# Seen rows by block, narrower compressed products, moved loads, and the last two tiles in two groups

## Chip, cores and metric

The kernel runs on the 8 cores of one Trainium2 chip. Cores 2b and 2b+1 work on sequence b of four: both compute the whole first attention and its dense layer, and each computes one half of the rows in the second attention and the last dense layer. The metric is the device time of the slowest core, in microseconds (us), median of the runs shown.

## What is computed

Four sequences of 1024 tokens with 256 channels go through four residual layers; `norm` is a layer norm without weights.

```
x = x + attn_a(norm(x)) ; x = x + ffn(norm(x)) ; x = x + attn_b(norm(x)) ; x = x + ffn(norm(x))

attn_a: 8 key heads, 4 query heads each, 8 channels per head; blocks of 16 tokens, windows of 64
  ck, cv = [mem ; relu((block + pos) @ cw1 + cb1) @ cw2 + cb2]     # memory slot, then 64 blocks
  csim   = q @ ck.T * scale, -1e30 where the block does not end before the query
  c_out  = softmax(csim) @ cv
  imp    = softmax([-1000 ; mean of csim[..., 1:] over the 4 query heads])[..., 1:]
  sel    = top_k(imp, 8), kept where imp > 1e-10
  f_out  = softmax(rq @ rk.T over the chosen blocks and, causally, the own block) @ v
  s_out  = softmax(rq @ rk.T over this and the previous window, causally) @ v
  out    = (g0 * c_out + g1 * f_out + g2 * s_out) @ w_out,  g = sigmoid(x @ w_gate + b_gate)
ffn: square(relu(h @ ternary(w_fc).T)) @ ternary(w_proj).T
```

## The kernel before

The program is a row of blocks with a barrier at each end: `project_a`, `attention_a`, `dense_stage` for the last two token tiles of 128, `project_b`, `attention_b`, `dense_stage` for the core's own four tiles.

**project_a** normalises the rows and computes queries, keys, values and gates. Queries and keys are split into three bf16 parts that add up to the f32 value, written to DRAM (`qd` by `write_queries`, L345; `kd`) and read back as stacked operands. It also builds the compressed keys (`cks`, copied to rows 0 to 47 of `A_Kc` at L363) and the compressed values, whose copy POOL issues at L639. SP issues all other DMAs in program order on one queue, and each wait holds back all that stands behind it.

**attention_a** works in 8 rounds: round r treats query tiles 2T and 2T+1 (T = r // 2, 256 tokens) for four of the eight key heads, the slots. A round has two parts. First maxima, the shift of each softmax: for each slot, compressed scores (`comp`, two calls of 16 products, and `imp`, 32 products, the sum over query heads), window scores (`win`, four calls), and fine scores (`fine`, 6 calls in rounds 0 and 1, 16 in 2 and 3, 32 later). PE fills one of two PSUM pairs and DVE reduces it. From `imp` DVE selects: exponential on ACT, sum, the eight largest of each row (`top0` to `top7`), threshold, and `match_replace` (`rep0` to `rep7`), then `sel`, a bias that POOL completes (`select`, L1436). PE transposes bias and maxima (`turn bias`, `turn max1`, `turn max2`), ACT copies them out, and SP loads them as extra rows of the queries (`bias_rows`, `comp_max_rows`, `max_rows`). Second, for each slot a step of 6 + 4T score banks: PE multiplies, ACT takes the exponential (L1195), POOL clears triangles, PE multiplies with the values.

A mask is part of a product. Rows 48 to 111 of the operands hold it: in `A_Qc` one row per block with 0 or -2^60 for each query (`qc_rows`, loaded by `load_seen`, 512 KB for each of 8 rounds), in `A_Kc` the unit matrix (`kc_rows`). All 64 columns (63 blocks, the memory slot last) are computed in every round, also those of blocks behind the query.

**The order** is a table. `make_plan` (L715) gives each piece of work a time counted in score banks: step n has its scores from `STEP_AT[n]` on, and the maxima of round r+1 and the compressed maxima and selection of round r+2 are spread over round r by `round_work` (L681), whose costs share out the space. Sorted by time, the table is walked by PE, ACT, DVE and POOL, each taking its own entries:

```python
    comps = [(1.25, "comp", w, 0), (1.25, "comp", w, 1), (1.5, "imp", w, 0)] if w < ROUNDS else []
    if r <= 0:
        return wins[:2] + comps + wins[2:] + fine
    return wins[:2] + comps + fine[:half] + wins[2:] + fine[half:]
```

Ahead of the scores, at negative times, stand all maxima of round 0 and the compressed maxima and selection of round 1. Each engine is in order, so a wait holds back all later entries of its engine.

**SP in attention_a** issues the loads of rounds 0 to 2, then in round r those of later rounds: window keys of r+2, seen rows and compressed queries of r+3, in round 0 also the ternary weights and all later weights (`load_weights`, 13 DMAs), and, once the values of two steps are done, the queries of r+2.

**dense_stage** (L1705) treats groups of PER = 2 tiles: transpose attention rows, project with `w_out`, add, layer norm, transpose, hidden products (`wfc`), relu, square, `wproj` products, add. With the last two tiles it has one group.

## Time and profile before

| | us |
|---|---|
| median of 3 runs | 835.33 (835.14 to 836.38) |
| the profiled execution | 834.82 |
| its span, slowest core (3) | 833.1 |
| spans of the 8 cores | 824.9 to 833.1 |

| busy on core 3 | us | share |
|---|---|---|
| PE (TensorE matmul) | 637.3 | 76% |
| DVE (VectorE) | 477.3 | 57% |
| ACT (ScalarE) | 377.1 | 45% |
| POOL (GpSimd) | 158.5 | 19% |

PEld is TensorE's weight load, SP the engine whose queue issues the DMAs. L985 means line 985 of the kernel above. A wait is idle time of an engine just before an instruction, with what ended it. PEclk is the granted TensorE clock as a share of full speed: 1.00 is 2.4 GHz, 0.50 is 1.2 GHz, and what lies between is a mean over a stretch. The shares of the whole span mix stages with different limits, so the stretches are read one by one.

### The profile page before, as it was taken

How to read it: one execution, taken by the hardware profiler on the slowest of the kernel's cores; microseconds unless marked ns; L12 is line 12 of the kernel's file. 1: busy time of each engine (PE TensorE's matmuls, PEld its weight loads, DVE VectorE, ACT ScalarE, POOL GpSimd, SP SyncE). 2: the span in 40 equal slices, each digit the busy share in tenths (PEclk: the TensorE clock that was granted, in tenths of full speed). 3: DMA queues.
4: the chain of work that ended last, by engine and by line, in shares of the span. 5: the costliest groups of instructions: out<-in, count | busy, mean ns of one | idle time of the engine just before them, and what ended most of it. 6: DMA issues, size and time to landing. Idle time of an engine off the chain costs nothing. (4 is left out here: it accounts for less than half of the span.)

```text
span 833.1 us, 19417 instructions; the slowest of 8 cores (824.9 to 833.1 us)
## 1 busy us (share of the span) xinstructions
PE 637.3 (76%) x6432; PEld 358.7 (43%) x6432; DVE 477.3 (57%) x933; ACT 377.1 (45%) x712; POOL 158.5 (19%) x413
## 2 busy tenths in 40 slices
PE   2962534487679989999899998895634789998767
PEld 2532423354445645556444443452522354453246
DVE  3574843577767588866988772100272877773042
ACT  1232002263365455654666677765132046666611
POOL 0053001222334322332223212323000000000000
PEclk9985556887899999999999999998777789999979
DMA  7588448415252232520220100001902201100000
GB/s 175 128 164 189 104 72 155 118 24 85 36 81 45 30 63 37 89 35 3 46 35 7 30 2 4 2 2 16 173 1 83 62 13 37 53 2 2 1 0 26
DMA packets 54258, 46.45 MB, mean 56 GB/s; under 512 B 11919, under 2 KB 49431, under 8 KB 53523
## 3 DMA queue, kind: packets, MB, share of 16 engines
q1 hardware_dynamic: 54099, 45.18, 27.5%
q8 instruction: 56, 0.92, 0.5%
q14 instruction: 39, 0.32, 0.2%
q0 software_dynamic: 64, 0.03, 0.0%
HBM read 32.86 MB, written 5.77 MB: 46 GB/s over the span
## 5 line engine op out<-in xcount | busy, mean ns | idle before, releaser
L1195 ACT ACTIVATE A_probs<-A_psum 128x512 f32<-128x512 f32 x384 | 215.0, 598 | 151.9 <-PE A_psum L985 149.4
L1282 DVE TENSOR_REDUCE A_max<-A_psum 128x1 f32<-128x768 f32 (+6 forms) x172 | 175.7, 1043 | 46.8 <-PE A_psum L985 46.3
L985 PE MATMUL A_psum<-A_Q,A_K 114*128 114x512 bf16 x288 | 100.0, 387 | 10.8 <-ACT A_probs L1195 9.4
L985 PE MATMUL A_psum<-A_K,A_Q 112*128 112x512 bf16 (+3 forms) x384 | 96.2, 343 | 14.5 <-DVE A_max L1282 11.6
L2486 DVE TENSOR_REDUCE B_max<-B_psum 128x1 f32<-128x512 f32 x128 | 81.0, 684 | 22.6 <-PE B_psum L2334 21.8
L2468 ACT ACTIVATE B_probs<-B_psum 128x512 f32<-128x512 f32 x128 | 72.0, 596 | 43.8 <-PE B_psum L2334 43.3
L985 PE MATMUL A_psum<-A_probs,Vf 128*32 128x256 f32 (+1 forms) x1280 | 79.9, 367 | 2.8 <-ACT A_probs L1195 1.2
L1433 POOL TENSOR_SCALAR_AFFINE_SELECT A_probs<-A_probs 128x256 f32<-128x256 f32 (+1 forms) x96 | 47.6, 498 | 148.3 <-ACT A_probs L1195 125.8
L1269 DVE TENSOR_REDUCE A_max<-A_psum 128x8 f32<-128x1024 f32 x32 | 38.7, 1222 | 34.6 <-PE A_psum L985 33.8
L2334 PE MATMUL B_psum<-B_Kb,B_Q 128*128 128x512 bf16 (+3 forms) x128 | 45.9, 358 | 14.3 <-PEq L1979 11.0
L985 PEld LDWEIGHTS A_psum<-A_K,A_Q 112*128 112x128 bf16 x384 | 30.5, 101 | 51.7 <-issue 40.5
L985 PEld LDWEIGHTS A_psum<-A_probs,Vf 128*32 128x32 f32 x1280 | 35.0, 110 | 38.6 <-issue 25.8
L2334 PE MATMUL B_psum<-B_Q,B_Kb 128*128 128x512 bf16 (+3 forms) x128 | 42.3, 338 | 6.1 <-ACT B_probs L2468 5.1
L985 PE MATMUL A_psum<-A_Kc,A_Qc 112*128 112x64 bf16 x512 | 23.9, 212 | 28.8 <-PEq L295 15.9
L985 PE MATMUL A_psum<-A_causal_q,A_identb 128*128 128x128 bf16 (+2 forms) x216 | 45.0, 244 | 0.0
L985 PE MATMUL A_psum<-A_KW,A_Q 112*64 112x128 bf16 x512 | 26.0, 260 | 21.7 <-DMA A_Q<-qd 12.7
L985 PEld LDWEIGHTS A_psum<-A_Q,A_K 114*128 114x128 bf16 x288 | 25.1, 98 | 38.5 <-issue 30.0
L2334 PE MATMUL B_psum<-B_corners,B_identb 128*128 128x32 bf16 x256 | 36.8, 182 | 0.0
L2391 PE MATMUL B_psum<-B_probs,B_V 128*32 128x512 f32 x256 | 34.1, 604 | 3.4 <-ACT B_probs L2468 3.4
L985 PEld LDWEIGHTS A_psum<-A_Kc,A_Qc 112*128 112x128 bf16 x512 | 22.0, 111 | 32.5 <-issue 31.6
L1362 DVE RECIPROCAL A_weights<-A_out_rows 128x24 f32<-128x24 f32 x32 | 9.4, 294 | 45.4 <-ACT A_out_rows L1214 45.4
L985 PEld LDWEIGHTS A_psum<-A_KW,A_Q 112*64 112x64 bf16 x512 | 20.8, 133 | 28.3 <-issue 28.1
(293 smaller groups left out, 1002.7 us busy)
## 6 DMA issues: line engine op xcount, KB each, us to landing
A_Qc<-in_qc_rows SPq DMA_DIRECT2D x8, 512.0 KB
A_Q<-A_biasT SPq DMA_DIRECT2D x32, 128.0 KB, 4.7
qd<-p_split SPq DMA_DIRECT2D x8, 384.0 KB, 5.6
A_Q<-qd SPq DMA_DIRECT2D x16, 192.0 KB
B_Dk<-in_b_dk SPq DMA_DIRECT2D x8, 384.0 KB
A_Q<-qd SPq DMA_DIRECT2D x16, 128.0 KB
A_Qc<-qd SPq DMA_DIRECT2D x8, 192.0 KB
A_KW<-A_K SPq DMA_DIRECT2D x12, 120.0 KB, 4.8
```

Of the source, the lines that this page charges most:

```text
L985: return nc.tensor.matmul(out, stationary, moving, start=start, stop=True, skip_group_check=True)
L1195: nc.scalar.activation(probs[:, e % NP, :], src, ACT.Exp, scale=SCALE_A).then_inc(s_ar, 1)
L1269: op = nc.vector.reduce_max(mx[:, 0, i].rearrange("p g t -> p t g"), src.rearrange("p (t g k) -> p t g k", t=2, g=GA), AX)
L1282: op = nc.vector.reduce_max(dst, src, AX)
L1362: nc.vector.reciprocal(orc[:, n % 2], och[:, n % 2, :, :, DA]).then_inc(s_rcp, 1)
L1433: nc.gpsimd.affine_select(part, part, pattern=[[0, g], [1, P]], base=0, channel_multiplier=-1, compare_op=ALU.is_ge, fill=0.0).then_inc(s_ ...
L2334: return nc.tensor.matmul(out, stationary, moving, start=start, stop=True, skip_group_check=True)
L2391: last = nc.tensor.matmul(psum[32 * g:32 * g + 32, 5 + u % 2, :], V[p][:, kt, :], probs[:, (GB * kt + g) % NP, :], start=(kt == 0), stop=True,
L2468: nc.scalar.activation(probs[:, k % NP, :], psum[:, 3 + k % 2, :], ACT.Exp, scale=SCALE_B).then_inc(s_p, 1)
L2486: nc.vector.reduce_max(mx[:, kh, g, qt:qt + 1], src, AX).then_inc(s_rf, 1)
```

## The change

**Blocks.** The memory slot moves from the last column to the first. Round r computes `blocks_of(r)` = 16, 32, 48, 64 columns (two rounds each) in `comp` and `imp`, in all DVE operations of the selection, in the exponential, and in the bias rows and contraction of `fine`. `A_Kc` exists once for each T: its mask rows (16 instead of 64) stand for the 16 blocks of the round's own 256 tokens, and the last of them also for every later block. So one table of 16 rows of seen blocks (`qc_rows`, 16 x 256) serves all rounds, and each of the four `A_Qc` buffers gets it once (`seen_rows`). The compressed score product has 66 rows instead of 114. POOL clears the block rows of `A_Q` that are no longer loaded.

**Selection.** The last step is one DVE operation, (rep >= 0) * own, in place of DVE's `sel` and POOL's `select`. `chi` and `clo` stand behind the eight maxima.

**Order.** `imp` comes before `comp`; the compressed maxima and selection of round 1 come behind round 0's fine maxima; those of round r+2 come before the first window maxima of round r+1, and in round 0 behind half of the fine maxima. Two rules set earliest times for the window maxima. The gates' first operation comes later.

**Loads.** Two of the three late waits of `project_a`'s SP program go; `write_queries` for 2 and 3 moves into `attention_a`, behind the loads of rounds 1 and 2, and the second half of the keys into round 1. PE waits for the compressed values at the first product with them. The memory value row is loaded directly into `A_Vc`. The later weights come in two parts, in rounds 0 and 3.

**Dense stage.** `dense_stage` takes the tiles of a group, `per`: 1 for the last two tiles (two groups of one), 2 at the end as before.

```diff
+C_MAX, C_ALL = 64, 66
-        "Kc": m.sb("A_Kc", [P, UA, NBLK], BF16),
+        "Kc": m.sb("A_Kc", [P, QT // 2, UA, NBLK], BF16),
...
-def load_seen(eng, I, A, r):
-    T, _ = round_of(r)
-    eng.dma_start(A["Qc"][r % NBC][R_BLK:R_MAX].rearrange("r u g t -> r (u g) t"),
-                  I["qc_rows"].bitcast(BF16)[:, SPAN * T:SPAN * T + SPAN].unsqueeze(1)
-                  .broadcast_to([NBLK, SLOTS * GA, SPAN])).then_inc(A["s_lc"][r % NBC], 16)
+def seen_rows(eng, I, Qc, sem):
+    eng.dma_start(Qc[R_BLK:C_MAX].rearrange("r u g t -> r (u g) t"), I["qc_rows"].bitcast(BF16).unsqueeze(1)
+                  .broadcast_to([C_MAX - R_BLK, SLOTS * GA, SPAN])).then_inc(sem, 16)
...
                 for row, part in enumerate(K_PARTS):
-                    sp.dma_start(A["Kc"][DA * row:DA * row + DA], cks[:, part]).then_inc(A["s_cmp"], 16)
-                write_queries(2)
-                write_queries(3)
+                    sp.dma_start(A["Kc"][DA * row:DA * row + DA].rearrange("r T u n -> r T (u n)"),
+                                 cks[:, part].rearrange("p h n -> p (h n)").unsqueeze(1)
+                                 .broadcast_to([DA, QT // 2, COLS])).then_inc(A["s_cmp"], 16)
                 sp.wait_ge(s_vs, 32)
-                sp.wait_ge(A["s_cmp"], 16 * 6)
-                sp.wait_ge(A["s_vc"], 16 * 2)
-                sp.wait_ge(A["s_qd"][1], 32)
...
+def blocks_of(r):
+    return SPAN // BLK * (r // 2 + 1)
...
-    comps = [(1.25, "comp", w, 0), (1.25, "comp", w, 1), (1.5, "imp", w, 0)] if w < ROUNDS else []
+    cost = 0.2 + blocks_of(w) / 64
+    comps = [(cost, "imp", w, 0), (cost, "comp", w, 0), (cost, "comp", w, 1)] if w < ROUNDS else []
+    half = len(fine) // 2
     if r <= 0:
-        return wins[:2] + comps + wins[2:] + fine
-    half = len(fine) // 2
-    return wins[:2] + comps + fine[:half] + wins[2:] + fine[half:]
+        return wins + fine[:half] + comps + fine[half:]
+    return comps + wins[:2] + fine[:half] + wins[2:] + fine[half:]
...
         for cost, tag, v, i in seq:
-            at = max(lo + (hi - lo) * done / total, STEP_AT[SLOTS * r] + WIN_AT if r and (tag, i) == ("win", 2) else at)
+            if (tag, i) == ("win", 0) and r in (1, 2):
+                at = max(at, start - 2)
+            if (tag, i) == ("win", 2) and r:
+                at = max(at, start + WIN_AT)
...
-                                last = add(out[:, col:col + NBLK], Qc[r % NBC][0:R_MAX, u, g, P * t:P * t + P],
-                                           Kc[0:R_MAX, u0 + u, :], col % GRP == 0)
+                                last = add(out[:, col:col + nb], Qc[r % NBC][0:C_MAX, u, g, P * t:P * t + P],
+                                           Kc[0:C_MAX, T, u0 + u, 0:nb], col % GRP == 0)
...
-                        op = nc.vector.tensor_scalar(selb[:], rep[:], 0.0, -NEG, ALU.is_lt, ALU.mult)
+                        op = nc.vector.scalar_tensor_tensor(out=bias[:].rearrange("p (u t) n -> p u (t n)", u=SLOTS),
+                                                            in0=rep[:].rearrange("p (u t) n -> p u (t n)", u=SLOTS), scalar=0.0,
+                                                            in1=own, op0=ALU.is_ge, op1=ALU.mult)
...
-            dense_stage(nc, m.sem, G, I, S, G["X"][:, TILES - PER:TILES], G["ATT"][:, TILES - PER:TILES], PER, "att", "w_out", None, None)
+            dense_stage(nc, m.sem, G, I, S, G["X"][:, TILES - PER:TILES], G["ATT"][:, TILES - PER:TILES], PER, 1, "att", "w_out", None, None)
```

**PE between round 0's last fine maxima and the first scores.** `A_K,A_Q` with `A_causal_q` is a fine maximum, `A_maxsplit` the turn of round 0's maxima, `A_KW,A_Q` a window maximum, `A_Q,A_K` a score, `A_bias` the turn of round 1's bias, `A_Kc,A_Qc` a compressed maximum. Before:

```order
L985 MATMUL A_psum<-A_K,A_Q 128x128 x8
L985 MATMUL A_psum<-A_causal_q,A_identb 128x512 x2
L1072 MATMUL A_psum<-A_identb,A_maxsplit 128x128
L1061 MATMUL A_psum<-A_identb,A_bias 64x128 x8
L1067 MATMUL A_psum<-A_identb,A_maxsplit_comp 64x128
L985 MATMUL A_psum<-A_KW,A_Q 64x128 x16
L985 MATMUL A_psum<-A_Q,A_K 128x512
```

And with the change:

```order
L1009 MATMUL A_psum<-A_K,A_Q 128x128 x8
L1009 MATMUL A_psum<-A_causal_q,A_identb 128x512 x2
L1098 MATMUL A_psum<-A_identb,A_maxsplit 128x128
L1009 MATMUL A_psum<-A_Kc,A_Qc 128x16 x64
L1009 MATMUL A_psum<-A_Q,A_K 128x512 x3
L1087 MATMUL A_psum<-A_identb,A_bias 64x128 x8
L1093 MATMUL A_psum<-A_identb,A_maxsplit_comp 64x128
L1009 MATMUL A_psum<-A_KW,A_Q 64x128 x16
```

Round 1's compressed maxima, 16 columns wide, now stand here, and three scores come before its bias and its first window maximum.

**SP between the compressed keys and the first load that round 1 needs** (the table's last rows of `project_a` and the first of `attention_a`; `qd<-p_split` is a query write). Before:

```order
L363 DMA A_Kc<-p_kres 8x512 x6
L350 DMA qd<-p_split 128x6x256 x4
L295 UNCONDITIONAL_BRANCH
L881 UNCONDITIONAL_BRANCH
L887 DMA A_KW<-in_kw_rows 66x4x640
```

With the change:

```order
L371 DMA A_Kc<-p_kres 8x4x512 x6
L306 UNCONDITIONAL_BRANCH
L895 UNCONDITIONAL_BRANCH
L901 DMA A_KW<-in_kw_rows 66x4x640
```

The four query writes are gone from here; they now stand behind the window key rows of round 2, ahead of that round's window keys.

**PE in the dense stage of the last two tiles.** Before:

```order
L1762 MATMUL att_psum<-ident_f,ATT 128x128 x4
L1770 MATMUL att_psum<-w_out,att_attT 128x256 x4
L1781 MATMUL att_psum<-ident_f,att_xn 128x128 x4
L1791 MATMUL att_psum<-att_xnT,wfc 128x256 x10
L1802 MATMUL att_psum<-wproj,att_hidden 128x256 x10
```

With the change:

```order
L1788 MATMUL att_psum<-ident_f,ATT 128x128 x4
L1796 MATMUL att_psum<-w_out,att_attT 128x256 x4
L1807 MATMUL att_psum<-ident_f,att_xn 128x128 x2
L1817 MATMUL att_psum<-att_xnT,wfc 128x128 x10
L1807 MATMUL att_psum<-ident_f,att_xn 128x128 x2
L1817 MATMUL att_psum<-att_xnT,wfc 128x128 x10
L1828 MATMUL att_psum<-wproj,att_hidden 128x256 x10
```

The hidden products are twice as many and half as wide, and the second tile's stand behind the first's.

## Rows read from the trace of the kernel before

**Rows 1.** the page's first line: span of the profiled execution
```profile
span 833.1 us, 19417 instructions; the slowest of 8 cores (824.9 to 833.1 us)
```

**Rows 2.** windows: length; busy PE, PEld, DVE, ACT, POOL; PEclk, DMA share, GB/s
```profile
75.00:123.50 48.50, 23.20 (x272) 17.76 (x272) 30.64 (x90) 5.14 (x8) 4.08 (x20) 0.54 0.47 96
123.50:181.90 58.40, 34.85 (x497) 23.01 (x500) 31.75 (x68) 17.79 (x35) 11.28 (x33) 0.73 0.54 107
181.90:233.10 51.20, 33.09 (x460) 20.12 (x448) 39.69 (x73) 19.75 (x39) 17.99 (x41) 0.83 0.33 53
233.10:577.00 343.90, 318.02 (x3758) 168.83 (x3758) 212.62 (x369) 214.78 (x418) 99.42 (x284) 0.99 0.19 31
577.00:605.00 28.00, 16.21 (x56) 12.48 (x56) 5.89 (x17) 4.23 (x7) 4.89 (x5) 0.76 0.76 140
```

**Rows 3.** windows, the score exponentials of L1195 alone, on ACT
```profile
123.50:181.90 58.40, 13.92 (x24) 0.73 0.54 107
181.90:233.10 51.20, 13.86 (x24) 0.83 0.33 53
```

**Rows 4.** waits of PE, 60 to 233 us: total, times, longest
```profile
PE A_psum L985 <- PEq L295: 15.9, 1, 15.9
PE A_psum L1061 <- POOL A_bias L1444: 13.2, 3, 7.0
PE A_psum L985 <- DMA A_Q<-qd: 12.7, 2, 6.6
PE A_psum L985 <- DMA A_Qc<-qd: 10.7, 1, 10.7
PE A_psum L985 <- DMA A_KW<-A_K: 6.3, 1, 6.3
```

**Rows 5.** timeline of PE, compressed-key products at either clock level
```profile
74.95 1.87 PE L985 MATMUL A_psum<-A_Kc,A_Qc 112*128 112x64 bf16 x32 [15.94 <-PEq L295]
226.32 1.11 PE L985 MATMUL A_psum<-A_Kc,A_Qc 112*128 112x64 bf16 x32
```

**Rows 6.** timeline of DVE, first two rounds' selections
```profile
76.58 2.29 DVE L1263 TENSOR_REDUCE A_max_comp<-A_psum 128x16 f32<-128x1024 f32 x2
80.06 0.69 DVE L1294 TENSOR_REDUCE A_impmax<-A_psum 128x8 f32<-128x512 f32 x1
85.72 0.23 DVE L1314 TENSOR_TENSOR A_above<-A_top,A_expsum 128x64 f32<-128x64 f32 x1
88.65 0.43 DVE L1333 TENSOR_SCALAR A_selected<-A_rep 128x512 f32<-128x512 f32 x1
95.22 2.36 DVE L1263 TENSOR_REDUCE A_max_comp<-A_psum 128x16 f32<-128x1024 f32 x2
111.39 0.20 DVE L1352 TENSOR_SCALAR A_maxsplit<-A_max 128x64 bf16<-128x64 f32 x1
```

**Rows 7.** timeline of ACT, then of POOL, same stretch
```profile
81.63 1.28 ACT L1200 ACT_TABLE_LOAD   x1 [14.70 <-DVE A_imp L1296]
89.23 1.25 POOL L1444 TENSOR_TENSOR A_bias<-A_selected,A_own_bias 128x512 bf16<-128x512 f32 x1 [12.95 <-DVE A_selected L1333]
```

**Rows 8.** timeline of the SP queue: DMA issues
```profile
65.04 4.17 SPq L363 DMA_DIRECT2D A_Kc<-p_kres  x6
69.31 3.94 SPq L350 DMA_DIRECT2D qd<-p_split  x4
139.57 0.47 SPq L1539 DMA_DIRECT2D t_raw<-in_w_proj  x1
```

**Rows 9.** timeline of PE, the last two tiles' dense stage
```profile
582.03 3.43 PE L1770 MATMUL att_psum<-w_out,att_attT 128*128 128x256 f32 x8 [2.10 <-ACT att_attT L1831]
590.31 1.09 PE L1781 MATMUL att_psum<-ident_f,att_xn 128*128 128x128 f32 x4 [4.85 <-DVE att_xn L1901]
592.22 6.05 PE L1791 MATMUL att_psum<-att_xnT,wfc 128*128 128x256 f32 x20 [0.82 <-ACT att_xnT L1841]
599.42 4.55 PE L1802 MATMUL att_psum<-wproj,att_hidden 128*128 128x256 f32 x20 [1.15 <-DVE att_hidden L1910]
```

More of the change, by code:

```diff
@@ L137, in sparse_buffers @@
     }
-C_LOADS, Q_LOADS, W_LOADS = 4, 3, 2
-A_CONSTANTS = 8
+C_LOADS, Q_LOADS, W_LOADS = 3, 3, 2
+A_CONSTANTS = 10
 def attention_constants(eng, I, A):
@@ L729, in make_plan @@
     fine = [e for e in round_work(-1) if e[1] == "fine"]
-    second = [(1.25, "comp", 1, 0), (1.25, "comp", 1, 1), (1.5, "imp", 1, 0)] + fine
-    second = with_selection(second, 1, 4)
+    second = with_selection([(1, "imp", 1, 0), (1, "comp", 1, 0), (1, "comp", 1, 1)], 1, 0)
     at = -200.0
-    for _, tag, v, i in first + second:
+    for _, tag, v, i in first + fine + second:
         put(at, tag, v, i)
         if tag == "select":
-            late = at + (2.5 if v == 0 else 0.5)
+            late = at + 2.5 if v == 0 else 2.5
             plan += [(late, "turn bias", v, 0), (late + 0.1, "turn max1", v, 0)]
@@ L784, in make_plan @@
         plan.append((t + d, tag, 0, 0))
-    return sorted(plan, key=lambda e: e[0])
+    return sorted((e for e in plan if e[1] != "select"), key=lambda e: e[0])
 A_PLAN = make_plan()
@@ L845, in attention_a @@
         s_wr = sems("a_window_rows_of_second_buffer")
+        s_zr = sems("a_block_rows_of_second_buffer_cleared")
+        s_sr = [sems(f"a_seen_rows{p}") for p in range(NBC)]
         s_w0 = [sems(f"a_window_key_rows{p}") for p in range(NBW)]
@@ L969, in _ @@
                         bias_rows(r + 2, 1)
-                sp.wait_ge(G["s_w"], 16 * WEIGHTS)
+                for part, n in enumerate(WEIGHTS):
+                    sp.wait_ge(G["s_w"][part], 16 * n)
             @block.tensor
@@ L1767, in project @@
                     te.wait_ge(s_at, n + 1)
-                    for j in range(PER):
+                    for j in range(per):
                         for k in range(2):
@@ L1799, in layer @@
                     wait(te, s_fin, n - 1)
-                    for j in range(PER):
+                    for j in range(per):
                         for c in range(FC):
@@ L2629, in constants @@
     c["kw_rows"] = bits(kw)
-    c["kc_rows"] = bits(np.concatenate([np.eye(NBLK), np.ones((2, NBLK))], 0))
+    kc = np.zeros((C_ALL - R_BLK, QT // 2, UA, NBLK), np.float32)
+    for T in range(QT // 2):
+        lo = SPAN // BLK * T
+        kc[0:BLK, T] = (b[None, :] == lo + i[:, None])[:, None, :]
+        kc[BLK - 1, T] = b >= lo + SPAN // BLK - 1
+    kc[BLK:] = 1.0
+    c["kc_rows"] = bits(kc.reshape(C_ALL - R_BLK, -1))
     return c
```

273 lines of the change are left out of this document (146 added, 127 removed).

## The prediction

> **What bounds the kernel now.** I read the windows by stage first, then the waits of PE, then the timelines at the places that they name. The profiled execution took 834.82 us, 0.5 us under the median of 835.33, and its span is 833.1 us [rows 1]; the sum below is made against it. Three stretches of the first attention matter. From 75 to 123.5 us no score is computed at all; PE is busy 23.2 of 48.5 us, at a granted clock of 0.54 [rows 2]. The two counts of 24 exponentials mark round 0 (123.5 to 181.9) and round 1 (181.9 to 233.1) [rows 3]: PE is busy 34.9 of 58.4 and 33.1 of 51.2 us, DVE 31.8 and 39.7 [rows 2], so nothing is full there. What fills the gaps are waits of PE: 15.9 us from its last work of the projection to the attention's first product, 13.2 for the bias rows that POOL makes (three times, longest 7.0), 12.7 for two loads of queries, 10.7 for the compressed queries of round 2, 6.3 for the window keys of round 1 [rows 4]. From 233.1 to 577 PE is busy 318.0 of 343.9 us at 0.99 [rows 2]: there it is the bound. The last two tiles' dense stage is 28 us in which PE is busy 16.2 [rows 2], a serial chain.
>
> **The start.** The six compressed-key DMAs are issued until 69.2 us, then four query writes until 73.3, and PE starts at 74.95 [rows 5, 8]. The writes are now issued later, inside the attention. PE still needs the compressed keys landed, which no row dates, so the gain lies between 0 and 5.7 us (74.95 less 69.2). I take 2.5, nearer to the time that the writes held the queue.
>
> **From the first product to the first score (75 to 123.5).** Four edits shorten this chain.
> - The importance product comes before the compressed maxima. The two maxima took 2.29 us ahead of it [rows 6]; now they lie beside the exponential. The table load of 1.28 us [rows 7] stays on the chain. -2.3.
> - Rounds 0 and 1 see 16 blocks and not 64. A reduction over 512 elements takes 0.69 us and an operation on 64 takes 0.23 [rows 6]; 128 elements lie near 0.30 between them. Three such operations save 0.4 each: -1.2. Eight maxima and eight replacements over 15 values and not 63 save about 0.05 each, -0.8, bounded by 0 and by 1.5.
> - The block choice was 0.43 us on DVE and 1.25 on POOL [rows 6, 7]; now it is one DVE operation with two inputs of 512, priced 0.69 as the 512-element row. -1.1 with the hand-over.
> - Round 1's compressed maxima and choice stood between round 0's window and fine maxima: from 95.22 to 111.39 us [rows 6] there are 16.2 us, of which six reductions of 1024 elements at 1.2 us (the pair of 2.29 us halved) are the fine maxima, 7.2. The other 9.0 go behind the fine maxima, and their PE part too. Round 0's bias rows must then land earlier against the fine maxima; that gives back about 1.5. And ahead of the first scores stood window products that waited 6.3 us for their keys [rows 4]; now three scores and the second bias transposes stand ahead of them. -6.
>
> The terms are -2.3, -1.2, -0.8, -1.1, -7.5 and -6, together -18.9; I take 18.5. Below, if the first scores wait for their maximum rows as long as the window keys were waited for, 12; above, with all waits gone, 24. The first score then starts near 102.5 us.
>
> **Rounds 0 and 1.** Queries of rounds 2 and 3 are now asked for at the earliest two score steps before their round, well after their load is issued, and the compressed queries of round 2 only after half of round 1's fine maxima. So the 12.7 and 10.7 us for queries lose their reason, and with POOL's choice gone what of the 13.2 lies behind the longest 7.0 [rows 4], 6.2 at most. What is late next is DVE. It has 31.8 us of work in round 0 [rows 2]; the narrower selection takes off 2.5, the moved gate operations add about 1.6. Round 1's window keys are still loaded after the maximum rows, so some 4 of the 6.3 us [rows 4] stay, now behind the third score. With DVE busy 85% of the rest, round 0 takes 31/0.85 + 4 = 40 us against 58.4: -18.4. Bounds: 34 (no wait left) and 55 (the loads stay late). Round 1 has 39.7 us of DVE work, less 2.5, at 88% busy 43 us against 51.2: -8.2, bounds 38 and 50. DVE was 78% busy in that round with the waits in it [rows 2]. The waits named above are 23.4 us and POOL's up to 6.2, which is where the 26.6 us of these two terms come from.
>
> The four query writes (4 x 128 x 6 x 256 values of two bytes, 1.6 MB) now stand in SP's queue ahead of round 2's window keys, the compressed queries of round 3 and the ternary weights (issued at 140.0 before [rows 8]). Their cover is round 0 itself. If it is gone, ACT stands at the weights' magnitudes at step 24.
>
> **Narrower products on PE.** 32 compressed products of 64 columns take 1.87 us at clock 0.50 and 1.11 at 1.00 [rows 5]: about 54 and 30 ns apart once the pipe's 0.2 us is off. By columns alone 16 of them would cost a quarter. I price the saving at nothing: in the first two stretches PE is not the bound, and later the products are 32, 48 and 64 columns wide, 384 products, at most 15 ns each for a third of them and 7 for another, 2.8 us. The other bound is 0.
> The Trainium skill, TensorE: Matmul & The Clock Gate, section "Wait — 56ns, not 53.3ns?", says that the distance between two matmuls' starts stays at about 25 ns however few columns they have. By it the 2.8 us would be at most 1.3. This trace has the 30 ns, and no row of it here shows narrower ones of this kind.
>
> **Rounds 2 to 7.** PE is at 92% [rows 2]. POOL's choice is gone from six rounds, and the compressed maxima come first. I take -1.5, bounds -8 and +8.
>
> **The dense stage.** Two tiles go as two groups of one. The projection of one tile is half of 3.43 us, so normalising starts 1.7 earlier [rows 9]; the row operations of one tile save about 1.4, its transposes 0.5 (half of 1.09 [rows 9]); the gap of 1.15 us before the last products [rows 9] is covered by the other tile; the last addition is 0.3 shorter. Against that stands one more copy between the two hidden products, 0.9. Sum -4.1, I take -4. Bounds: if a product of 128 columns costs as much as one of 256, the 6.05 us of hidden products double [rows 9] and the stage is 2 us longer; at best -6.
>
> **Sum.** -2.5 - 18.5 - 18.4 - 8.2 - 1.5 - 4 = -53.1. Against 834.8 that is 781.7; with half a microsecond to the median, 782.
>
> **Rivals.**
> - *The transfers stay late* (0.20). The writes push back the compressed queries of rounds 2 and 3 and the ternary weights. For it: 107 GB/s and a DMA share of 0.54 over all of round 0 before [rows 2]; against it: each load of seen rows shrinks from 64 rows to 16, and four of the eight go. Round 0 then takes its upper bound of 55 us, 15 more: 797.
> - *Both engines close up* (0.13). With the waits gone PE's clock rises from 0.73 and 0.83, and rounds 0 and 1 take their lower bounds, 11 us less, and the first chain 3: 768.
> - *Handed back* (0.04). PE waits for DVE's selection at the head of each later round, the +8 bound, and the transfers are late too: 797 + 9.5 = 806.
> - *Slower: PE's clock* (0.02). Place: rounds 2 to 7, with a DVE-bound start leaving PE at the lower level of 1.2 GHz for part of the time. Price: 318.0 us of PE work at 0.99. At 0.73, as in round 0 [rows 2], they are 431 us, 87 more than the stretch, and the kernel ends near 869. It decides from a mean clock of 0.79 downwards, where 318 x 0.99 / 0.79 = 399 us, 55 more than 343.9, eat the 53. Against it: 0.99 in this very stretch, and the work in it hardly changes.
> - *The change doesn't do what it says* (0.01): the waits turn up at other loads, no change.
>
> **How the numbers follow.** The forecast, 782 with a range of its own of 773 to 791, has 0.60. The wide range reaches to the first two rivals: 766 to 801. What a measurement of this kernel can tell from no change is about 0.2%, 1.7 us. All cases but the last two are faster: 0.97 faster, 0.01 the same, 0.02 slower.
>
> **What would show it.** First score near 102 us (right), above 110 (the first chain is wrong). 24 score exponentials within 40 us, then 24 within 43; no wait of PE for A_Q or A_Qc over 3 us in the first and none for POOL's bias at all. DVE over 75% busy in both rounds. The stretch of the other 336 exponentials within 3 us of 343.9. Dense stage 24 us and not 28. Wrong: ACT idle before L1572's magnitudes (the ternary weights late), PEclk below 0.9 after round 1, or a first product still at 75 us.

## The result: 798.3 us, and where the time went

| | before | with the change |
|---|---|---|
| median of the runs | 835.9 | 798.3 |
| span of the profiled execution, slowest core | 833.1 (core 3) | 796.3 (core 4) |
| spans of the 8 cores | 824.9 to 833.1 | 791.0 to 796.3 |

The ratio is 0.9549 with a 95% interval of 0.9531 to 0.9568: 37.7 us faster, where 53 were forecast. One of the four runs of each kernel (851.2 and 819.2 us) fell into a slower state; the medians hold it, the ratios and intervals of this document go by the others. To see which part fell short I cut the span of every core at the same events (PE's first compressed product, and the starts of ACT's 1st, 25th, 49th and further score exponentials, PE's first product of the next blocks) and took the mean over the eight cores:

| stretch | before | change | difference | forecast |
|---|---|---|---|---|
| to the first product of the attention | 74.8 | 74.4 | -0.4 | -2.5 |
| first product to first score | 48.2 | 32.7 | -15.5 | -18.5 |
| round 0 | 55.3 | 42.3 | -13.0 | -18.4 |
| round 1 | 51.6 | 47.1 | -4.5 | -8.2 |
| rounds 2 and 3 (80 exponentials) | 102.3 | 101.6 | -0.7 | |
| exponentials 128 to 168 | 43.5 | 44.4 | +0.9 | |
| exponentials 168 to 224 | 60.2 | 63.5 | +3.3 | |
| exponentials 224 to 384 | 132.9 | 132.7 | -0.2 | |
| rounds 2 to 7 together | 338.9 | 342.2 | +3.3 | -1.5 |
| dense stage, to the next block's first product | 35.2 | 30.8 | -4.4 | -4 |
| mean span | 829.2 | 793.4 | -35.8 | -53.1 |

What is left, -1.3, lies almost all (-1.1) behind the dense stage, in blocks that the change doesn't touch. Each column comes from one execution. In nine executions of kernels that share the start of the changed one, the mean first product lies between 73.3 and 74.4 us, so a difference of under 1 us in one stretch says little; by that spread the start gained some 0.5 to 1.5 us. The profile of the change, its slowest core (core 4), by the same kind of windows as [rows 2]; the columns are length, busy PE, PEld, DVE, ACT and POOL, then PEclk, DMA share and GB/s:

```profile
75.16:107.20 32.04, 20.08 (x248) 12.52 (x249) 21.17 (x71) 3.33 (x6) 3.51 (x22) 0.50 0.50 84
107.20:151.60 44.40, 41.21 (x501) 22.44 (x499) 28.41 (x83) 18.71 (x37) 10.51 (x32) 0.58 0.56 137
151.60:198.70 47.10, 39.40 (x462) 20.86 (x462) 39.03 (x75) 20.23 (x40) 15.69 (x37) 0.70 0.27 49
198.70:545.60 346.90, 318.43 (x3776) 169.07 (x3771) 215.06 (x370) 215.02 (x418) 96.08 (x282) 0.99 0.16 27
```

The second and third lines are rounds 0 and 1. PE was busy 34.9 of 58.4 us in round 0 before [rows 2]; now it is busy 41.2 of 44.4, at a granted clock of 0.58 and no longer 0.73. It is as full as in rounds 2 to 7, at little over half of their clock. These are the slowest cores of their executions: in the mean over the eight cores the clock of round 0 went from 0.71 to 0.68, so it did not rise when the waits went. Its waits in the same part of the span, to be held against [rows 4] (total, times, longest):

```profile
PE A_psum L1009 <- PEq L306: 17.4, 1, 17.4
PE A_psum L1087 <- DVE A_bias L1367: 4.4, 3, 2.1
PE A_psum L1009 <- DVE A_max L1313: 4.4, 6, 3.1
PE A_psum L1009 <- DMA A_KW<-A_K: 3.2, 1, 3.2
PE A_psum L1009 <- DMA A_Q<-A_maxT: 2.2, 1, 2.2
```

The waits for A_Q<-qd (12.7 us) and A_Qc (10.7) and POOL's 13.2 are gone on this core; what is left is the block switch, DVE and three loads waited for 1.9 to 3.2 us each (the third, `A_Q<-A_biasT`, is not in the lines above). No run puts the loads of the queries or POOL's part of the selection back, so what these two are worth is read from the waits alone. The first product hardly moved: the timeline of SP, POOL and PE there.

```profile
64.80 6.36 SPq L371 DMA_DIRECT2D A_Kc<-p_kres  x6
```

```profile
67.92 1.98 POOL L644 DMA_DIRECT2D A_Vc<-c_cv  x2
74.67 1.80 POOL L1444 MEMSET A_Q<- 64x2048 f32 x1 [4.77 <-POOLq L306]
```

```profile
75.16 1.43 PE L1009 MATMUL A_psum<-A_Kc,A_Qc 64*128 64x16 bf16 x48 [17.41 <-PEq L306]
77.31 0.57 PE L1009 MATMUL A_psum<-A_Kc,A_Qc 64*128 64x16 bf16 x16 [0.72 <-DVE A_imp L1326]
```

SP has its last compressed key issued at 71.2 us (6.4 us for six transfers, 4.2 before [rows 8]: each now has four copies), but POOL, whose two transfers of the compressed values were issued until 69.9, goes on only at 74.7. In these traces every engine ends the block with a DRAIN, and all go on together (at 74.6 us here) once the last one is done. The trace has these instructions (ns, then when they start); first of the change, core 4, then of the kernel before, core 3:

```profile
L306 DVEq DRAIN  x1: 720/720/720, 64.2 to 64.2; - x1
L306 ACTq DRAIN  x1: 629/629/629, 66.1 to 66.1; - x1
L306 POOLq DRAIN  x1: 6391/6391/6391, 68.0 to 68.0; - x1
L306 SPq DRAIN  x1: 407/407/407, 71.3 to 71.3; - x1
```

```profile
L295 POOLq DRAIN  x1: 5991/5991/5991, 68.1 to 68.1; - x1
L295 SPq DRAIN  x1: 7/7/7, 74.1 to 74.1; - x1
```

POOL's takes 6.4 us and ends at 74.4, last of all. It also ended at 74.1 in the kernel before, behind the last query write (73.3 us): with the writes gone the block would still have ended there, unless POOL's transfers had landed sooner. And the dense stage, against [rows 9]:

```profile
550.41 3.66 PE L1796 MATMUL att_psum<-w_out,att_attT 128*128 128x256 f32 x8 [1.47 <-ACT att_attT L1857]
556.35 0.41 PE L1807 MATMUL att_psum<-ident_f,att_xn 128*128 128x128 f32 x2 [2.28 <-DVE att_xn L1927]
557.37 4.05 PE L1817 MATMUL att_psum<-att_xnT,wfc 128*128 128x128 f32 x20 [0.61 <-ACT att_xnT L1867]
561.26 0.38 PE L1807 MATMUL att_psum<-ident_f,att_xn 128*128 128x128 f32 x2
562.35 2.47 PE L1817 MATMUL att_psum<-att_xnT,wfc 128*128 128x128 f32 x20 [0.71 <-ACT att_xnT L1867]
564.66 4.48 PE L1828 MATMUL att_psum<-wproj,att_hidden 128*128 128x256 f32 x20
```

The first transposes of the normalised rows come 5.9 us behind the start of the projection and not 8.3, the second tile's hidden products take 2.5 us, and the last products wait for nothing.

### The profile page after: what moved, and what is told of

Same layout as the page of the kernel before. It is cut to its first block and busy times, and to the rows that moved or that the text cites. A ratio compares the mean times of both kernels' runs of the same rounds, so it can differ in the third digit from the quotient of the medians.

```text
span 796.3 us, 19463 instructions; the slowest of 8 cores (791.0 to 796.3 us)
## 1 busy us (share of the span) xinstructions
PE 648.3 (81%) x6434; PEld 354.4 (45%) x6452; DVE 468.3 (59%) x944; ACT 377.9 (47%) x718; POOL 153.8 (19%) x407
## 5 line engine op out<-in xcount | busy, mean ns | idle before, releaser
L1009 PE MATMUL A_psum<-A_Q,A_K 114*128 114x512 bf16 x288 | 102.3, 397 | 9.4 <-ACT A_probs L1225 5.8
L1009 PE MATMUL A_psum<-A_K,A_Q 112*128 112x512 bf16 (+8 forms) x384 | 98.9, 353 | 10.6 <-DVE A_max L1313 7.9
L2494 ACT ACTIVATE B_probs<-B_psum 128x512 f32<-128x512 f32 x128 | 71.9, 596 | 43.7 <-PE B_psum L2360 43.1
L1009 PE MATMUL A_psum<-A_probs,Vf 128*32 128x256 f32 (+1 forms) x1280 | 83.2, 380 | 3.7 <-POOL A_probs L1471 1.6
L1009 PEld LDWEIGHTS A_psum<-A_probs,Vf 128*32 128x32 f32 x1280 | 35.8, 113 | 42.4 <-issue 30.0
L2360 PE MATMUL B_psum<-B_Kb,B_Q 128*128 128x512 bf16 (+3 forms) x118 | 43.2, 366 | 12.2 <-PEq L2005 10.2
L1009 PEld LDWEIGHTS A_psum<-A_K,A_Q 96*128 96x128 bf16 (+3 forms) x384 | 31.2, 103 | 49.3 <-issue 37.6
L2360 PE MATMUL B_psum<-B_Q,B_Kb 128*128 128x512 bf16 (+3 forms) x120 | 39.6, 335 | 5.5 <-ACT B_probs L2494 4.5
L1009 PE MATMUL A_psum<-A_Kc,A_Qc 64*128 64x16 bf16 (+3 forms) x512 | 18.1, 184 | 22.5 <-PEq L306 17.4
L1485 POOL TENSOR_TENSOR A_weights<-A_weights,GT 128x24 f32<-128x24 f32 x32 | 8.2, 255 | 137.3 <-DVE A_weights L1398 137.3
L1009 PEld LDWEIGHTS A_psum<-A_causal_q,A_identb 128*128 128x128 bf16 x216 | 20.9, 102 | 27.1 <-issue 7.7
L2360 PEld LDWEIGHTS B_psum<-B_Kb,B_Q 128*128 128x128 bf16 x128 | 12.7, 99 | 37.8 <-issue 35.4
```

Source lines behind the costliest of these rows:

```text
L1009: return nc.tensor.matmul(out, stationary, moving, start=start, stop=True, skip_group_check=True)
L1485: nc.gpsimd.tensor_tensor(orc[:, z], orc[:, z], gate, ALU.mult).then_inc(outs.sem, 1)
L2360: return nc.tensor.matmul(out, stationary, moving, start=start, stop=True, skip_group_check=True)
L2494: nc.scalar.activation(probs[:, k % NP, :], psum[:, 3 + k % 2, :], ACT.Exp, scale=SCALE_B).then_inc(s_p, 1)
```

## Experiments

Each edit is made on the changed kernel. Ratios are against the kernel before, run beside it; the change itself has 0.9549. Stretches are means over the eight cores of one execution, as in the table. Where an edit leaves a stretch as it is, its mean differs between runs by up to 1.1 us at the start, 0.8 in round 0, 0.2 in round 1 and 1.4 in exponentials 168 to 224.

### What fills rounds 0 and 1: more work for PE, more work for DVE

```diff
-                        last = add(out, K[0:R_ALL, u0 + j, P * i:P * i + P], q[0:R_ALL, 0, j, 2 * gp:2 * gp + 2, :], True)
+                        for _ in range(3 if r < 2 else 1):
+                            last = add(out, K[0:R_ALL, u0 + j, P * i:P * i + P], q[0:R_ALL, 0, j, 2 * gp:2 * gp + 2, :], True)
```

(and the same for the score product of the other half). Expected:

> In rounds 0 and 1 alone each of the three 512-column score products of a step is computed three times instead of once (same result): 48 more products, 24 in each round. Theory A: PE is the bound at a mean clock of 0.58 and 0.70, so they cost 24 x 0.213/0.58 + 24 x 0.213/0.70 = 16 us: 814; less, down to 810, if the longer busy stretches raise the clock. Theory B (DVE bounds them): below 5 us, 803 or less.

```diff
+                    if 0 <= at < STEP_AT[2 * SLOTS] and tag in ("comp", "imp", "win", "fine"):
+                        if extra % 3 == 0:
+                            wait(ve, s_more, extra // 3)
+                            nc.vector.reduce_max(more[:], caus_q[:].unsqueeze(1).broadcast_to([P, 8, P]), AX).then_inc(s_more, 1)
+                        extra += 1
```

> In rounds 0 and 1 alone 14 more maxima over 1024 values on DVE (1.2 us each, 16.8 us in all), one ahead of every third maxima operation, into a tile of its own. Theory A (PE bounds): most of it fits beside, DVE being busy 28.4 of 44.4 and 39.0 of 47.1 us: at most 5 us, 803 or less. Theory B (DVE bounds): 13 to 17 us, 811 to 815.

| | ratio (interval) | round 0 | round 1 |
|---|---|---|---|
| the change | 0.9549 (0.9531 to 0.9568) | 42.3 | 47.1 |
| more for PE | 0.9607 (0.9563 to 0.9651) | 45.2 | 47.9 |
| more for DVE | 0.9636 (0.9596 to 0.9675) | 43.5 | 53.6 |

Neither theory holds for both rounds. In round 0 six of the added DVE operations (7.2 us) cost 1.2 us: DVE is not its bound. In round 1 eight of them (9.7 us) cost 6.5: there it is, for the most part. The added products cost 2.9 and 0.8 us and not 16, and the reason is in the clock. Windows of 8 us on core 4, first of the change, then with the added products:

```profile
112.00:120.00 8.00, 8.00 (x79) 4.22 (x76) 6.11 (x5) 2.39 (x4) 0.82 (x4) 0.50 0.20 49
120.00:128.00 8.00, 8.00 (x108) 4.10 (x106) 3.61 (x6) 1.72 (x4) 1.04 (x2) 0.50 0.97 229
128.00:136.00 8.00, 8.00 (x80) 3.74 (x83) 7.13 (x36) 3.85 (x8) 1.23 (x5) 0.58 0.93 221
```

```profile
112.00:120.00 8.00, 7.32 (x100) 4.09 (x96) 6.89 (x6) 3.65 (x7) 0.91 (x5) 1.00 0.25 50
120.00:128.00 8.00, 5.17 (x115) 3.34 (x115) 3.20 (x7) 1.97 (x6) 1.04 (x2) 0.84 0.98 231
```

With the change PE is recorded busy for all of 16 us and its clock stays at 0.50, the lower of its two levels (1.2 GHz); with more 512-column products in the same place it is at 1.00 for the first 8 us, the upper one (2.4 GHz), and at 0.84 for the next. From 112 to 120 us all eight cores have 1.00 with the added products, where those of the change have 0.50 to 0.98; the time at 0.50 falls from 23.8 to 18.4 us in round 0 and from 21.3 to 15.8 in round 1 (means). The cores of one and the same execution show what the clock is worth: round 0 of core 6 of the change, beside core 4's 44.4 us at 0.58 above.

```profile
106.40:145.70 39.30, 34.49 (x500) 19.98 (x499) 27.54 (x78) 18.61 (x37) 10.55 (x32) 0.77 0.65 155
```

The same instructions take 34.5 and not 41.2 us of PE, and the round is 5.1 us shorter. The eight cores of that execution, in the order of the time that each spent at clock 0.50 in round 0, by the clock records of the trace:

| core | 6 | 2 | 7 | 3 | 1 | 0 | 5 | 4 |
|---|---|---|---|---|---|---|---|---|
| us at clock 0.50 | 18.3 | 19.0 | 20.9 | 22.4 | 22.5 | 25.0 | 28.6 | 33.6 |
| round 0, us | 39.3 | 40.5 | 41.3 | 42.9 | 43.0 | 43.1 | 43.5 | 44.4 |

The more time at 0.50, the longer the round, on all of them. This goes together; it does not by itself say which comes first. Another wait stands close behind: on four cores (1, 3, 6 and 7) PE waited for the compressed queries of round 2, 1.3 to 4.3 us in all, longest on core 1 (clock 0.74). SP issues them only after round 1's bias rows:

```profile
PE A_psum L1009 <- DMA A_Qc<-qd: 4.3, 1, 4.3
```

### Idle time filled, to hold the clock

```diff
+                for _ in range(56):
+                    nc.tensor.matmul(bank(H_BANK).rearrange("p (x k) -> p x k", x=4), A["identb"][:],
+                                     A["caus_q"][:].unsqueeze(1).broadcast_to([P, 4, P]), start=True, stop=True, skip_group_check=True)
```

(and 8, 4, 4 and 4 such products at four waits of the attention)

> The changed kernel with idle PE time filled by 512-column products whose result nobody reads: 56 behind the projection's last product, 8, 4, 4 and 4 at the four waits between the first importance product and the first score. Theory A (round 0 is bound by PE at a low granted clock, which follows how densely PE worked before): the clock is at 0.81 or 1.00 and not 0.50 from 75 us on, the first score comes 2 to 3 us earlier, round 0 takes 36 to 38 us and not 42 to 44: 788 to 792. If the clock falls back at once between the fillers: 798 to 800, and the fillers cost what they overrun.

Ratio 0.9551 (0.9527 to 0.9574), no change. The clock did follow the filling products (0.78 to 1.00 on every core from 64 to 72 us), but not for long: from 104 to 112 us it was back at 0.50 on six cores. Round 0 took 43.0 us, with 25.6 us of it at 0.50 in the mean, where the change has 23.8: the filling did not raise the clock of round 0 at all, so this run does not say what a higher clock would be worth there. Nor would the clock have been everything: on the slowest core, with a mean clock of 0.74, PE waited 2.4 us for the choice of the blocks (`A_bias`) and 2.1 for A_Qc. What the round takes with the clock held, or with the queries issued earlier, was not tried.

### Round 1's long pieces on DVE

> The changed kernel with the ternary work of DVE (two sums of 1.45 us, six cut operations of 0.85 to 1.5 us) taken apart: each of the eight stands alone, 3 scores from the next, the last three in round 2. Theory B1 (round 1 is bound by DVE and by the two stalls that its long pieces cause, PE waiting 2.1 us at 165 and 3.1 at 183 us, each followed by clock 0.50): round 1 falls from 47.1 to 42 to 44 us, the next 80 exponentials rise by at most 1: 794 to 795. If PE's clock in round 1 is low for another reason: 46 to 47 us and 797 to 799.

```diff
-    for d, tag in ((0, "tabs"), (6, "tsum"), (10, "total"), (14, "tcut0"), (20, "tcut1")):
+    for d, tag in ((0, "tabs"), (6, "tsum0"), (9, "tsum1"), (12, "total"), (16, "tcut00"), (19, "tcut01"), (22, "tcut02"),
+                   (25, "tcut10"), (28, "tcut11"), (31, "tcut12")):
```

The place in the profile of the change, DVE first, then PE:

```profile
181.26 1.11 DVE L1601 TENSOR_SCALAR pd_relu<-t_raw,t_thr,t_mean 128x1280 f32<-128x1280 f32 x1
182.29 0.94 DVE L1602 TENSOR_SCALAR pd_rows<-t_raw,t_nthr,t_mean 128x1280 f32<-128x1280 f32 x1
183.34 1.49 DVE L1604 TENSOR_TENSOR wfc<-pd_relu,pd_rows 128x1280 f32<-128x1280 f32 x1
184.75 2.35 DVE L1313 TENSOR_REDUCE A_max<-A_psum 128x2 f32<-128x1024 f32 x2
```

```profile
160.24 1.00 PE L1009 MATMUL A_psum<-A_probs,Vf 128*32 128x256 f32 x16
...
182.75 0.28 PE L1009 MATMUL A_psum<-A_causal_q,A_identb 128*128 128x128 bf16 x2
186.11 1.44 PE L1009 MATMUL A_psum<-A_Kc,A_Qc 64*128 64x48 bf16 x32 [3.09 <-DVE A_max L1313]
...
191.56 1.51 PE L1009 MATMUL A_psum<-A_probs,Vf 128*32 128x256 f32 x16
```

For 3.5 us DVE does the ternary cut and no maximum; PE fills both pairs and then waits 3.1 us. Then its clock is low: 16 value products that took 1.00 us at 160 us take 1.51. With the pieces apart round 1 falls from 47.1 to 43.3 us and the next 80 exponentials rise from 101.6 to 102.7. The ratio is 0.952 (0.9478 to 0.9561), whose interval overlaps that of the change. The time is the one of theory B1, but the run does not show its cause. The last three cuts (3.4 us) now start behind round 1, so DVE is busy 35.4 us in it and not 39.2 (mean), and in a round that DVE bounds that alone could give most of the 3.8 us. The clock is the smaller part: core 1 spends 20.5 us of the round at 0.50, as most cores of the change do, and takes 44.0 us where those take 46.6 to 47.2; cores 6 and 7 spend 27.3 us there and still take only 44.9. Against the load alone as the cause stands the next experiment, which also takes the gates (1.6 us of DVE) out of round 1: that gave 0.2 us. Shorter pieces without less work in the round were not tried.

### The 3.3 us of rounds 4 and 5

> The changed kernel with one number of the order changed: the two gate operations of DVE (0.25 and 1.35 us, from round 1 on) stand 16 scores later in their round. Theory G (rounds 2 to 7 lose 3.3 us because these two, the last replacements and the new one-step selection of 0.85 us stand in one row of 2.9 us without a maximum, PE waits 3.0 us for a free pair and then runs at clock 0.50 for some 6 us): the stretch from exponential 168 to 224 falls from 63.5 to 60.2 to 61 us, round 1 by up to 1 us: 794 to 795. If the stretch stays at 62.5 or more, the loss has another reason (a later load, the order of the compressed maxima): 798.

```diff
-    plan += [(STEP_AT[SLOTS * (2 * T - 1)] + 12, "gate", T, 0)
+    plan += [(STEP_AT[SLOTS * (2 * T - 1)] + 28, "gate", T, 0)
```

The place in the profile of the change:

```profile
376.71 0.25 DVE L1403 TENSOR_SCALAR GT<-GT 128x192 f32<-128x192 f32 x1
377.07 1.35 DVE L1405 RECIPROCAL GT<-GT 128x192 f32<-128x192 f32 x1
...
378.73 0.85 DVE L1367 SCALAR_TENSOR_TENSOR A_bias<-A_rep,A_own_bias 128x512 bf16<-128x512 f32 x1 [0.17 <-DVE A_rep L1358]
379.51 2.08 DVE L1313 TENSOR_REDUCE A_max<-A_psum 128x1 f32<-128x896 f32 x2
```

```profile
377.38 0.38 PE L1009 MATMUL A_psum<-A_Q,A_K 114*128 114x512 bf16 x1
380.74 0.90 PE L1009 MATMUL A_psum<-A_K,A_Q 112*128 112x512 bf16 x2 [2.98 <-DVE A_max L1313]
...
382.10 1.94 PE L1009 MATMUL A_psum<-A_probs,Vf 128*32 128x256 f32 x16
...
388.68 0.86 PE L1009 MATMUL A_psum<-A_probs,Vf 128*32 128x256 f32 x16
```

Between two maxima DVE has the gates, the last replacement and the one-step selection, 2.8 us. PE waits 3.0 us; behind it 16 value products take 1.94 us and 6.6 us later 0.86. With the gates moved the longest such wait is 1.2 us, the clock is 1.00 on every core from 340 to 420 us, and the stretch takes 61.8 us on all eight cores instead of 62.5 to 64.7: -1.7 of the 3.3 (the eight other runs that leave this order alone have 62.8 to 64.2 as a mean). In the whole time this is too little to be seen (0.9552, 0.952 to 0.9584).

> The changed kernel with one line of the order put back: from round 1 on the first two window maxima stand before the compressed maxima and the selection again. It tells where the 3.4 us of rounds 2 to 7 come from. If from the selection at the head of the round (PE waited 3.0 us for DVE at 380 us and ran at 0.50 for some 8 us behind it): the stretch from exponential 168 to 224 falls from 62.4 to 64.7 back to 60.2 us, and the kernel to 794 to 795. If the 3.4 us come from elsewhere: that stretch stays at 62 to 65.

```diff
-    return comps + wins[:2] + fine[:half] + wins[2:] + fine[half:]
+    return wins[:2] + comps + fine[:half] + wins[2:] + fine[half:]
```

Ratio 0.9519 (0.9496 to 0.9541): the old order of the later rounds is probably the better one; its interval still overlaps that of the change (0.9531 to 0.9568). The stretch falls to 62.3 and the one ahead of it from 44.4 to 44.0, while round 1 rises to 49.2. Order and gates each explain a part of the 4.2 us (0.9 and 3.3) that exponentials 128 to 224 lost; together 1.7 + 1.6 of them, if they add. What the rest is stays open.

### The start of the attention

> The changed kernel, with the compressed keys written for the first 256 tokens alone in the projection (the copies for the other three come by one transfer inside the attention), and the copy of the compressed values issued by ACT instead of POOL, with the wait for it moved to ACT's first copy of bias rows. Theory S1: POOL's two transfers (issued until 69.9 us, POOL's next operation at 74.7) hold the block's end; with them gone and SP's issues 2.2 us shorter the first product starts at 70 to 72 us instead of 75.2, and all stages behind it move along: 794 to 795. Theory S2: something else holds it (instruction fetch, PE's own branch): still 74.5 to 75.5, 798.

```diff
-                    sp.dma_start(A["Kc"][DA * row:DA * row + DA].rearrange("r T u n -> r T (u n)"),
...
+                    sp.dma_start(A["Kc"][DA * row:DA * row + DA, 0], cks[:, part]).then_inc(A["s_cmp"], 16)
-                    nc.gpsimd.dma_start(A["Vc"][NBLK * hp + 1:NBLK * hp + NBLK, hp, :, 0:DA], cv[:]).then_inc(A["s_vc"], 16)
+                    nc.scalar.dma_start(A["Vc"][NBLK * hp + 1:NBLK * hp + NBLK, hp, :, 0:DA], cv[:]).then_inc(A["s_vc"], 16)
```

The timeline of SP, POOL and PE, core 4:

```profile
62.58 5.13 SPq L371 DMA_DIRECT2D A_Kc<-p_kres  x6
```

```profile
68.49 1.80 POOL L1451 MEMSET A_Q<- 64x2048 f32 x1 [2.72 <-POOLq L306]
```

```profile
73.45 1.42 PE L1012 MATMUL A_psum<-A_Kc,A_Qc 64*128 64x16 bf16 x48 [17.90 <-DMA A_Kc<-p_kres]
```

S1 is right on the block's end: POOL goes on at 68.5 us and not at 74.7. Its DRAIN there takes 1.2 us on every core, where the change has 4.6 to 6.8, while ACT's, right behind the same two transfers, takes 0.4 to 0.8. In the mean over the cores the last DRAIN ends at 68.7 us and not at 73.6; 0.8 of these 4.9 us are a projection that ran earlier, as DVE's end shows. But PE's first product starts at 73.45, now held by the compressed keys, which land about 5.7 us after their last issue at 67.7. The mean first product is at 72.7 us and not 74.4 (73.3 in the earliest run that leaves the start alone); of this nothing is left in the time (0.9562, 0.954 to 0.9585).

> The changed kernel with the four query writes of indices 2 and 3 back in the projection, behind the compressed keys. Theory A (PE's clock bounds rounds 0 and 1, no transfer does): the first product moves from 75.2 to about 76.4 us, since SP ended its compressed keys at 71.2 and the writes took 4 us; 799 to 800, and rounds 0 and 1 stay 44 and 47 us. Theory C (the writes in front of the loads of round 0 cost time there): rounds 0 and 1 get shorter, below 796.

The edit puts the two calls of `write_queries` back behind the compressed keys. Ratio 0.9577 (0.9539 to 0.9616). First product at 76.3 us, first chain 34.8 and not 32.7, rounds 0 and 1 as with the change (42.2 and 47.0): the writes cost nothing in round 0, and ahead of the first score the move is worth 4.0 us by the stretches, 1.9 to the first product and 2.1 behind it; by the ratios it is 2.3 us.

### Three terms priced by undoing them

> The changed kernel with all 64 columns again in the compressed and importance products, the selection and the bias rows of every round; loads and order stay. This prices the narrowing. Theory A (rounds 0 and 1 are bound by PE at a low granted clock): 32 products of 16 columns were 1.00 us at clock 0.50 against 1.87 for 64 columns, so 128 products of the first two rounds give back 3.5 us ahead of the first score, 128 products of rounds 2 and 3 some 3 us in rounds 0 and 1, and DVE's wider selections 2 x 2.5 us on the first chain: about 798 + 11 = 809. Theory B (DVE's chain bounds rounds 0 and 1): the same first chain, and 4 x 2 us of wider DVE work in rounds 0 and 1 instead: 813. If the narrowing was worth only what the prediction gave it: 798 + 5 = 803.

```diff
-    return SPAN // BLK * (r // 2 + 1)
+    return NBLK
```

(the costs of the table keep their values, so that the order stays)

> The changed kernel with the compressed maxima and the selection of round 1 ahead of round 0's fine maxima again, not behind them. It prices the term of 7.5 us of the prediction. If that term was right: the stretch from the first product to the first score grows from 32.7 to 39 to 41 us, and the kernel to 804 to 806. If the work hides behind the transfers of the bias rows in either place: 33 to 35 us, 798 to 800.

```diff
-    for _, tag, v, i in first + fine + second:
+    for _, tag, v, i in first + second + fine:
```

> The changed kernel with the last two tiles' dense stage in one group of two again. From the two profiles the stage's first product to the next block's first product is 30.5 us against 34.3: the kernel should be 3.5 to 4 us slower, 801 to 802. If the half-wide products and the extra copy had cost what the shorter chain saves, no change: 798.

```diff
-            dense_stage(nc, m.sem, G, I, S, G["X"][:, TILES - PER:TILES], G["ATT"][:, TILES - PER:TILES], PER, 1, "att", "w_out", None, None)
+            dense_stage(nc, m.sem, G, I, S, G["X"][:, TILES - PER:TILES], G["ATT"][:, TILES - PER:TILES], PER, 2, "att", "w_out", None, None)
```

| undone | ratio (interval) | first chain | round 0 | round 1 | dense |
|---|---|---|---|---|---|
| nothing | 0.9549 (0.9531 to 0.9568) | 32.7 | 42.3 | 47.1 | 30.8 |
| narrowing | 0.9645 (0.9603 to 0.9688) | 33.8 | 48.7 | 47.9 | 31.3 |
| round 1's selection behind the fine maxima | 0.9580 (0.9549 to 0.9611) | 35.7 | 41.3 | 47.1 | 31.1 |
| two groups of one tile | 0.9628 (0.9608 to 0.9648) | 32.3 | 42.8 | 47.1 | 35.2 |

The narrowing is worth 1.1 us ahead of the first score and 6.4 in round 0. It is not PE's: PE is busy 35.2 of 47.8 us there. What comes is a wait for round 1's selection, that now stands among the first scores (with the change it is 1.5 us), and one for a load:

```profile
PE A_psum L1087 <- DVE A_bias L1367: 5.6, 1, 5.6
PE A_psum L1009 <- DMA A_Qc<-qd: 3.3, 1, 3.3
```

The order of round 1's selection is worth 3.0 us in the chain, 1.0 of it given back in round 0, and not 7.5; undone, PE waits 4.3 us for the maximum rows before the first score and not 2.2, so in the new place the selection fills part of that wait. The two groups are worth 4.4 us.

### All of it together

> The changed kernel with what the earlier runs suggest, together: the gate operations 16 scores later, the ternary work in single pieces, the compressed keys and values of the projection as in the start experiment, and from round 2 on the first two window maxima ahead of the compressed maxima. If the pieces add up as they did alone (stages, mean of the cores: start and first chain -1.0 us, round 1 -3.8, exponentials 168 to 224 -1.7 by the gates and -1 by the order, 128 to 168 -0.4): 793.4 - 7.9 = 785.5 in the profile, 790 by the clock of the runs, ratio 0.945. Rival: what one piece gains another stage gives back, since PE's granted clock of rounds 0 and 1 follows the waits: 794 to 797.

Ratio 0.9441 (0.9393 to 0.9489), median 790.5 us: faster than the changed kernel too. Rounds 0 and 1 of its core 4:

```profile
107.70:150.70 43.00, 35.24 (x505) 20.21 (x507) 27.70 (x78) 18.55 (x38) 10.51 (x32) 0.74 0.65 142
150.70:188.50 37.80, 31.81 (x408) 17.84 (x412) 30.53 (x61) 19.65 (x40) 13.22 (x40) 0.86 0.35 61
```

Round 1 has 37.8 us there and 37.0 as a mean, 10 less than with the change, where the ternary pieces alone gave 3.8. Much of it is work that left the round: DVE is busy 30.5 us in it on core 4 and not 39.0, and PE has 408 products and not 462. The last three ternary cuts, the gates and 64 compressed products of 48 columns with their maxima now come behind it. The clock follows: the cores that spend none of the round at 0.50 take 34.5 and 34.6 us, those with 10.2 us there 37.6 to 38.2. How much each gives was not tried. Part comes back behind it (exponentials 48 to 128 in 104.8 us and not 101.6, where PE is the bound), and round 0 is 1.4 longer (its new copy of the compressed keys is waited for, up to 4.2 us). The mean span is 784.3 us, and the sum of the pieces gave 785.5.

## Why the prediction was right, and where it was not

The direction and the range held (798.3 in 766 to 801), and the waits that it named went; the forecast of 782 was 16 us too low. The time lies outside the forecast's own range of 773 to 791, which had 0.60, and inside the wide one only because that reaches to a rival whose mechanism did not occur: this much is luck. One of its own signs of being wrong, "a first product still at 75 us", came true. By its steps:

- **Start, -2.5: -0.4.** The bounds "0 to 5.7" held. The step that failed takes "the time that the writes held the queue" for the cause. POOL's DRAIN behind its two transfers ended at 74.1 us in the very trace that the prediction was read from, behind the last write at 73.3; with the change it ends at 74.4 and is the last. Behind it stood the landing of the keys, as the start experiment shows. The move of the writes was worth 1.9 us only because the keys' own issue had grown, from 4.5 to 6.0 us in the mean.
- **First chain, -18.5: -15.5.** First score at 107.2 us, between the 102 and 110 of the list. The term for round 1's selection was mis-sized: 7.5 taken, 3.0 measured, 1.0 of it given back in round 0. The narrowing gave 1.1 for 2.0. The moved writes gave 2.1 that the list does not have. The other 9.3 us (`imp` first, the choice in one step, the scores ahead of the window maxima) no run separates.
- **Round 0, 40 us: 42.3 (44.4 on the slowest core).** The step that failed is "What is late next is DVE". DVE was 64% busy, not over 75, and six more operations on it (7.2 us) cost 1.2 us. PE's 34.9 us of work at 0.73 had been read as a busy share of 60% with room; by an estimate they are 25 us at full clock and up to 51 at 0.50. The sum has no term for the clock, and a rival let it rise when the waits went. It did not: 56% of the round was spent at 0.50 in the mean over cores, 48% before, and on the slowest core PE was 93% busy at 0.58. The cores' rounds of 39.3 to 44.4 us stand in the order of their time at 0.50. That the clock sets the round is thus read from the cores beside each other; no run changed it alone. And the wait for the compressed queries did not quite "lose its reason": 10.7 us became 0 to 4.3, by core.
- **Round 1, 43 us: 47.1.** Here DVE is the bound, as said, but not at "88% busy": 39.0 of 47.1 is 83%. The step that failed is that share. The rest is in part PE's wait for DVE's long pieces, 2.1 and 3.1 us, and the low clock behind each. Taken apart they gave the 43 us, but with 3.4 us of DVE's work moved out of the round, so how much the waits cost stays open.
- **Narrower products, priced at nothing: right for PE as far as seen, but the narrowing as a whole was under-priced.** It is worth 6.4 us in round 0, where the waits without it are for DVE's selection and for a load, and I had 2.5 us of DVE work there. 48 products of 16 columns take 1.43 us at clock 0.50 (75.16 us above), (1.43 - 0.2) / 47 = 26 ns apart, where columns alone would make it a quarter of the 54 ns of [rows 5], 13 or 14. The Trainium skill, TensorE: Matmul & The Clock Gate, section "Wait — 56ns, not 53.3ns?", has about 25 ns as the least distance, and this trace agrees with 26.
- **Rounds 2 to 7, -1.5: +3.3,** inside the bound of 8. The sign was wrong. The rival "Handed back" had the mechanism, PE waiting for DVE's selection, in one round instead of six; 1.7 us are the gates' place, the order has another part.
- **Dense stage, -4: -4.4.** Right as a sum. Of its terms the rows show one: the first normalised transposes come 2.3 us sooner behind the projection's start, where 3.1 were taken.
- **Rivals.** The time came out at the one of "the transfers stay late", 797, by another mechanism: round 0 has no wait for a load on the slowest core, and moving the writes away made it no shorter. "Both engines close up" had the clock the wrong way round. The rival on the clock was put into rounds 2 to 7, where it stayed at 0.99; its place was rounds 0 and 1.

## What to carry to other kernels

Turn PE's busy time into work: busy times granted clock. It is a rough figure (round 0 of the change gives 23.9 us on core 4 and 26.6 on core 6, for the same instructions). Divided by 0.50 it says how long the stage can take when waits go but the clock does not rise, and that belongs into the sum beside the engine that seems next. Look on an engine that feeds PE for rows of operations without one that PE waits for: a row longer than the two buffers cover costs PE a wait (3.0 us at the gates here) and slower products behind it (1.94 us for 0.86), so long work goes in between, one operation at a time. When an experiment moves work, compare the engine's busy time in the stage as well: a shorter stage may only have less to do. And before a queue's issues are priced at a block's end, look at the DRAIN of every engine, POOL's too.
